# V projected one block ahead, K in token order, attention output copied by VectorE alone, and the first loads regrouped, in a transformer layer on eight cores

### What is the reference?

```python
# x: (16, 2048, 1024); 16 heads of 64
Q = (x @ Wq.T).reshape(b, s, h, hd); K = ...Wk...; V = ...Wv...
scores = jnp.einsum('bshd,bstd->bsht', Q, K) / math.sqrt(hd)   # heads against heads, within ONE token
attn = softmax(scores, axis=-1)
out = jnp.einsum('bsht,bstd->bshd', attn, V).reshape(b, s, dm) @ Wfc.T
x1 = layernorm(x + out)
# feed-forward: a small net (1024 -> 1024 -> 512 -> 256 -> 1, gelu, sigmoid) gives each token one
# coupling c; three cycles of  o = o + c * twist(o);  a global net on the mean of x1 enters c
x2 = layernorm(x1 + ffn(x1))
```

### Which lines change?

The chunks of block 0 are done in the order Q, K, V, and V of block 1 follows at once; from block 1 on the V slots of a block compute V of the next block, and the last block's hold Y chunks. The lags and the number of slots shrink (151 to 147). xT of block 0 and wq, wk, wv come as 14 f32 pieces of 1 MB through four staging buffers on SyncE's queue, and VectorE casts them; before, GpSimd's queue cast them on the way. wfc is loaded behind the first gather of V, w1 in slot 52 to a place of its own. Scores read K in token order within a unit (runs of 8 elements), where they read it with a stride of 4; the eviction of K writes that order, and V's matmuls take every fourth column of xT as weights. V is stored to DRAM in head-major pieces of 128 bytes and gathered in pieces of 512 bytes (before: stored in rows of 2 KB, gathered in pieces of 128 bytes). VectorE copies both halves of the weighted sum. The transposes of x1 move to the next FC slot.

```diff
-LAG_S = 17
-LAG_T = 19
-LAG_FC = 23
-LAG_X = 25
-NSLOT = 151
+LAG_S = 12
+LAG_T = 14
+LAG_FC = 19
+XSLOT = {LAG_FC + 4 * j + (4 if j < NT - 2 else 2): j for j in range(NT)}
+NSLOT = 147
...
             j = (t - LAG_FC) // 4
             add_dense("FC", j, 0, t)
             add_dense("FC", j, 1, t)
+        elif r == 0:
+            for ch in (2 * p, 2 * p + 1):
+                add_dense("QKVV"[ch // 8], ch // 24, ch % 8, t)
         elif r < NB and p in QKV_ORD:
             for ch in (2 * QKV_ORD[p], 2 * QKV_ORD[p] + 1):
-                add_dense("VQK"[ch // 8], r, ch % 8, t)
-        elif r == NB and p in QKV_ORD:
-            for _ in range(F_FIRST[p % 4]):
-                add_dense("YZ"[f // 8], 0, f % 8, t)
-                f += 1
+                if ch < 16:
+                    add_dense("QK"[ch // 8], r, ch % 8, t)
+                elif r + 1 < NB:
+                    add_dense("V", r + 1, ch % 8, t)
+                else:
+                    add_dense("Y", 0, ch % 8, t)
+        elif r == NB and p in QKV_ORD and f < 8:
+            add_dense("Z", 0, f, t)
+            f += 1
...
-    w1 = at("w1", 8192, BF16, 32768)
+    Vp = [at("Vp%d" % i, 1024, BF16, o) for i, o in enumerate(
+        [164096 + 2048 * i for i in range(4)] + [188672 + 2048 * i for i in range(4)])]
+
+    F0 = [at("F0%d" % i, 2048, F32, o) for i, o in enumerate((147712, 155904, 139392, 49152))]
+
+    w1 = at("w1", 8192, BF16, 147712)
...
-    yY = [at("Y0", 4096, F32, 147712), at("Y1", 4096, F32, 98304)]
+    yY = [at("Y0", 4096, F32, 32768), at("Y1", 4096, F32, 98304)]
...
                 o = uu * 512 + g
                 mm = te.matmul(S[u % 2][:, g * 128:(g + 1) * 128],
                                bass.AP(QX, o, [[8192, 72], [4, 128]]),
-                               bass.AP(KX, o, [[8192, 72], [4, 128]]),
+                               bass.AP(KX, uu * 512 + g * 8, [[8192, 72], [32, 16], [1, 8]]),
                                start=True, stop=True)
...
+            if a == 0 and kind in "QK" and c % 2 == 0:
+                te.wait_ge(sCV, (3 if kind == "Q" else 7) + c // 2)
+            if a == 0 and kind == "V":
+                te.wait_ge(sCV, 12 + 2 * (c % 2))
             out = DB[BANK[i]][:, :]
             for k in range(8):
                 if kind == "V":
-                    l = xT[a % 2][:, k * 512 + (c // 2) * 128: k * 512 + (c // 2) * 128 + 128]
+                    l = bass.AP(xT[a % 2], k * 512 + c // 2, [[4096, 128], [4, 128]])
                     r = wv[:, k * 1024 + (c % 2) * 512: k * 1024 + (c % 2) * 512 + 512]
...
                 scores(u)
             if 0 <= ut < NU:
                 transposes(ut)
+            if t in XSLOT:
+                x1_transposes(XSLOT[t])
             for i in d[:1]:
                 dense(i)
...
-            if t >= LAG_X and (t - LAG_X) % 4 == 0 and (t - LAG_X) // 4 < NT:
-                x1_transposes((t - LAG_X) // 4)
...
             a.wait_ge(sDN, i + 1)
             if kind == "V":
                 v = 4 * b + c // 2
-                if v >= 2:
-                    a.wait_ge(dVs[v % 2], 64 * (v // 2))
-                a.activation(Vs[v % 2][:, (c % 2) * 512: (c % 2) * 512 + 512], src, AF.Copy).then_inc(sEV, 1)
+                if v >= 10:
+                    a.wait_ge(dVs[v % 2], 16 * (v // 2 - 2))
+                dst = Vp[v] if v < 8 else Vs[v % 2]
+                a.activation(dst[:, (c % 2) * 512: (c % 2) * 512 + 512], src, AF.Copy).then_inc(sEV, 1)
...
             elif kind == "K":
-                a.activation(bass.AP(Ks, c * 32, [[4096, 128], [256, 16], [1, 32]]),
-                             src.rearrange("p (u t) -> p u t", u=16), AF.Copy).then_inc(sEV, 1)
+                a.activation(bass.AP(Ks, c * 32, [[4096, 128], [256, 16], [8, 4], [1, 8]]),
+                             src.rearrange("p (u i g) -> p u g i", u=16, g=4), AF.Copy).then_inc(sEV, 1)
...
-        def evict_even(u):
-            j = u // 4
-            a.wait_ge(sAV, u + 1)
-            if u % 4 == 0 and j >= 4:
-                a.wait_ge(sDN, IDX[("FC", j - 4, 1)] + 1)
-            a.activation(bass.AP(attT, (j % 4) * 1024 + (u % 4) * 32, [[4096, 64], [8, 4], [128, 8], [1, 8]]),
-                         bass.AP(AVB, 0, [[512, 64], [128, 4], [8, 8], [1, 8]]), AF.Copy).then_inc(sAVe, 1)
...
-            for i in d[:1]:
-                evict(i)
-            if 0 <= ut < NU:
-                evict_even(ut)
-            for i in d[1:]:
+            if t in XSLOT and t < NSLOT - 4:
+                evict_x1(XSLOT[t])
+            for i in d:
...
-        def evict_odd(u):
+        def evict_av(u):
             j = u // 4
-            v.wait_ge(sAVe, u + 1)
+            v.wait_ge(sAV, u + 1)
             if u % 4 == 0 and j >= 4:
                 v.wait_ge(sDN, IDX[("FC", j - 4, 1)] + 1)
+            v.tensor_copy(bass.AP(attT, (j % 4) * 1024 + (u % 4) * 32, [[4096, 64], [8, 4], [128, 8], [1, 8]]),
+                          bass.AP(AVB, 0, [[512, 64], [128, 4], [8, 8], [1, 8]])).then_inc(sAVe, 1)
             v.tensor_copy(bass.AP(attT, 64 * 4096 + (j % 4) * 1024 + (u % 4) * 32,
                                   [[4096, 64], [8, 4], [128, 8], [1, 8]]),
                           bass.AP(AVB, 64, [[512, 64], [128, 4], [8, 8], [1, 8]])).then_inc(sAVo, 1)
...
+        for i in range(14):
+            v.wait_ge(dF[i % 4], 16 * (i // 4 + 1))
+            if i < 2:
+                v.tensor_copy(xT[0][:, i * 2048:(i + 1) * 2048], F0[i % 4][:, :]).then_inc(sCV, 1)
+            else:
+                w = (wq, wk, wv)[(i - 2) // 4]
+                v.tensor_copy(bass.AP(w, (i - 2) % 4 * 256, [[8192, 128], [1024, 8], [1, 256]]),
+                              F0[i % 4][:, :].rearrange("p (k c) -> p k c", k=8)).then_inc(sCV, 1)
...
+            if t - 1 in XSLOT:
+                token_sum(XSLOT[t - 1])
+            if t == 119:
...
+            if b == 1:
+                g.wait_ge(sCV, 14)
+            if b == 2:
+                g.wait_ge(sDN, IDX[("V", 0, 7)] + 1)
+            if b >= 3:
                 g.wait_ge(sDN, IDX[("K", b - 2, 7)] + 1)
             g.dma_start(xT[b % 2][:, :], dxT.ap()[b]).then_inc(dXT[b % 2], 16)
 
...
-        load_x(0)
-        g.dma_start(wv[:, :], dwv.ap()).then_inc(dWA[0], 16)
-        g.dma_start(wq[:, :], dwq.ap()).then_inc(dWA[1], 16)
-        g.dma_start(wk[:, :], dwk.ap()).then_inc(dWA[2], 16)
-        load_x(1)
         g.dma_start(QX[64:72, :], dmu.ap()).then_inc(dMK, 16)
         g.dma_start(KX[64:72, :], dmw.ap()).then_inc(dMK, 16)
         g.dma_start(ident[:, :], did.ap()).then_inc(dID, 16)
...
+        load_x(1)
+        g.wait_ge(dVl[0], 256)
+        g.dma_start(wfc[:, :], dwfc.ap()).then_inc(dWF, 16)
+
         for t in range(NSLOT):
-            if t % 16 == 0 and 2 <= t // 16 + 1 < NB:
-                load_x(t // 16 + 1)
-            if t == 118:
-                g.wait_ge(sDN, IDX[("V", NB - 1, 7)] + 1)
+            if t % 16 == 13 and t // 16 + 2 < NB:
+                load_x(t // 16 + 2)
+            if t == 52:
                 g.dma_start(w1[:, :], dw1.ap()).then_inc(dW1, 16)
...
-            for i in range(4):
-                row = (b % 2) * 512 + (tt * 4 + i) * 4
-                s.dma_start(bass.AP(vD, row * D, [[64 * D, 8], [D, 4], [1, D]]),
-                            Vs[v % 2][i * 32:(i + 1) * 32, :]).then_inc(dVs[v % 2], 16)
+            s.dma_start(bass.AP(vD, (b % 2) * 512 * D + tt * 64, [[4096, 128], [256, 16], [1, 64]]),
+                        (Vp[v] if v < 8 else Vs[v % 2])[:, :].rearrange("p (h d) -> p h d", h=16)
+                        ).then_inc(dVq if b == 1 else dVs[v % 2], 16)
 
         def gather_v(b):
-            s.wait_ge(dVs[0], 128 * (b + 1))
-            s.wait_ge(dVs[1], 128 * (b + 1))
+            if b == 1:
+                s.wait_ge(dVq, 64)
+            else:
+                s.wait_ge(dVs[0], 32 * max(b, 1))
+                s.wait_ge(dVs[1], 32 * max(b, 1))
             if b >= 2:
                 s.wait_ge(sAV, 16 * (b - 1))
             for h in range(16):
-                s.dma_start(bass.AP(V2[b % 2], h * 8 * 4160, [[4160, 8], [64, 64], [1, 64]]),
-                            bass.AP(vD, (b % 2) * 512 * D + (2 * (h % 8) + h // 8) * 64, [[64 * D, 8], [D, 64], [1, 64]])
-                            ).then_inc(dVl[b % 2], 16)
+                s.dma_start(bass.AP(V2[b % 2], h * 8 * 4160, [[4160, 8], [256, 16], [1, 256]]),
+                            bass.AP(vD, (b % 2) * 512 * D + (2 * (h % 8) + h // 8) * 256,
+                                    [[4096, 8], [32768, 16], [1, 256]])).then_inc(dVl[b % 2], 16)
...
+        for i in range(14):
+            if i >= 4:
+                s.wait_ge(sCV, i - 3)
+            if i < 2:
+                src = bass.AP(dxT, i * 2048, [[4096, 128], [1, 2048]])
+            else:
+                src = bass.AP((dwq, dwk, dwv)[(i - 2) // 4], (i - 2) % 4 * 256, [[8192, 128], [1024, 8], [1, 256]])
+            s.dma_start(F0[i % 4][:, :], src).then_inc(dF[i % 4], 16)
```

(122 more changed lines are left out.)

### What did one profiled run look like?

How to read it: one execution, slowest core, us unless ns; L and a number is a source line. 1 busy time by engine, 2 the same in 40 slices (tenths; PEclk the granted TensorE clock), 3 DMA queues, 4 the chain that set the end, 5 groups by cost and what they waited for, 6 DMA issues and landing times.

```text
span 1231.4 us, 22291 instructions; the slowest of 8 cores (1220.0 to 1231.4 us)
## 1 busy us (share of the span) xinstructions
PE 1062.5 (86%) x5936; PEld 528.9 (43%) x5936; DVE 683.6 (56%) x1217; ACT 766.2 (62%) x2066; POOL 178.1 (14%) x389
## 2 busy tenths in 40 slices
PE   0367999998999999999995878999999999999952
PEld 0123555554555555555552444344444444444410
DVE  0000466665666666666664663928475666657485
ACT  0112676775767667677664655767676767677765
POOL 1000000000000000000010001005233250504062
PEclk9778999999999999999997998999999999999977
DMA  9967447655565466764889212011515151513225
GB/s 160 170 104 97 84 124 182 110 129 132 135 180 112 123 139 134 182 110 123 188 159 205 78 70 69 1 30 58 137 35 139 35 137 42 156 47 101 70 103 188
DMA packets 188934, 140.92 MB, mean 114 GB/s; under 512 B 133111, under 2 KB 162039, under 8 KB 186878
## 3 DMA queue, kind: packets, MB, share of 16 engines
q1 hardware_dynamic: 185870, 117.57, 38.4%
q0 software_dynamic: 2944, 21.92, 10.4%
HBM read 94.23 MB, written 50.37 MB: 117 GB/s over the span
## 4 chain that ended last, share of the span: by engine, by line
PE 57%; DVE 12%; issue 11%; DMA 9%; ACT 8%; SPq 1%; DVEq 1%; ACTq 0%; POOL 0%; POOLq 0%
PE D L323 38%; DMA v_scr<-Vs 5%; PE S L345 4%; PE S L242 3%; DVE tmp L831 3%; DMA KX<-Ks 2%; PE AV L270 2%; DMA wv<-wv 2%; PE AV L345 2%; PE T L345 2%; ACT Pe L493 2%; DVE Z L848 2%; PE T L255 2%; ACT h L562 1%; PE X L361 1%
## 5 line engine op out<-in xcount | busy, mean ns | idle before, releaser
L493 ACT ACTIVATE Pe<-S,nm 128x128 bf16<-128x128 f32 x512 | 181.3, 369 | 140.8 <-DVE nm L759 140.5
L323 PE MATMUL D<-xT,w 128*128 128x512 bf16 x768 | 185.6, 381 | 0.7
L323 PE MATMUL D<-wv,xT 128*128 128x512 bf16 x512 | 126.1, 394 | 52.0 <-DMA wv<-wv 28.1
L759 DVE TENSOR_REDUCE nm<-S 128x4 f32<-128x512 f32 x128 | 87.9, 687 | 128.4 <-PE S L242 126.7
L778 DVE CAST attT<-AV 64x256 bf16<-64x256 f32 x128 | 53.5, 418 | 169.2 <-ACT attT L535 168.0
L323 PE MATMUL D<-wfc,attT 128*128 128x512 bf16 x512 | 127.0, 393 | 13.4 <-DVE attT L778 13.4
L345 PE MATMUL S<-h,w 128*128 128x512 bf16 x384 | 115.8, 383 | 24.3 <-ACT h L562 23.9
L323 PE MATMUL D<-xT,wq 128*128 128x512 bf16 x512 | 123.1, 386 | 6.2 <-ACT Vs L505 6.2
L323 PE MATMUL D<-xT,wk 128*128 128x512 bf16 x512 | 119.7, 379 | 0.0
L323 PEld LDWEIGHTS D<-xT,w 128*128 128x128 bf16 x768 | 74.6, 98 | 91.0 <-issue 4.7
L528 ACT ACTIVATE PT<-T 128x512 bf16<-128x512 bf16 x128 | 76.5, 598 | 56.3 <-PE T L255 56.1
(11 more groups left out here) (136 smaller groups left out, 1757.1 us busy)
## 6 DMA issues: line engine op xcount, KB each, us to landing
xr<-xr SPq DMA_DIRECT2D x32, 512.0 KB, 5.6
s_scr<-s SPq DMA_DIRECT2D x32, 512.0 KB, 3.0
sL<-s_scr SPq DMA_DIRECT2D x28, 512.0 KB, 5.1
out<-oT SPq DMA_DIRECT2D x28, 384.0 KB, 4.3
xT<-xT POOLq DMA_DIRECT2D x8, 1024.0 KB, 10.3
v_scr<-Vs SPq DMA_DIRECT2D x128, 64.0 KB
V<-v_scr SPq DMA_DIRECT2D x128, 64.0 KB
QX<-Qs SPq DMA_DIRECT2D x32, 256.0 KB, 4.9
```

What stands on the lines that cost most here:

```text
L323: mm = te.matmul(out, l, r, start=(k == 0), stop=(k == 7))
L493: ins = a.activation(Pe[u % 2][:, g * 128:(g + 1) * 128], S[u % 2][:, g * 128:(g + 1) * 128], AF.Exp, bias=nm[:, j:j + 1], scale=1.0, accu ...
L759: v.tensor_reduce(nm[:, j:j + 4], S[u % 2][:, :].rearrange("p (g t) -> p g t", g=4), AX.X, ALU.max, negate=True).then_inc(sNM, 1)
```

### What were the times without the change?

| | before |
|---|---|
| device time, median of 3 runs | 1238.65 us (1236.28 to 1240.45) |
| the profiled execution | 1232.97 us, span 1231.4 us (slowest of 8 cores; 1220.0 to 1231.4 us) |
| TensorE busy | 1062.5 us (86%) |
| TensorE weight loads | 528.9 us (43%) |
| VectorE busy | 683.6 us (56%) |
| ScalarE busy | 766.2 us (62%) |
| GpSimd busy | 178.1 us (14%) |
| mean granted clock of TensorE by core | 0.955 to 0.959 |
| DMA moved | 140.92 MB, mean 114 GB/s; 133,111 of 188,934 packets under 512 B |

### What did the forecast say?

The prediction took TensorE to bound the attention stage, idle at the front and one late stall. Front 30, stall 13, K's order 20 and idle time 17 sum to 80 us less: 1159 us, range 1120 to 1195.

### Did it help?

Change in run time: -2.4%.

The changed kernel takes 1211.73 us (median of 5) against 1239.35 us for the kernel before beside it: a ratio of 0.9761 (95% interval 0.9725 to 0.9797), 28 us faster by the medians. That is outside the predicted range of 1120 to 1195 us. The profiled execution took 1201.87 us.

A forecast was written before the change was run, and what follows sets the result against it.

The forecast's parts named there:

- the front: Before the first weighted sum: Q and K first in 1 MB pieces, V stored last, gives back about 30 us.
- the stall: Last block's scores waited 12.63 us for K's shuffle while w1 was loading; w1 in slot 52 saves 13 us.
- the steady part: 112 slots of 4.75 us from 119.65 to 651.87 us: 20 us less from K's order, 17 us from idle time.
- the 128-byte pieces: In V's stores: with the f32 loads they might keep the DMA engines busy and end the front 20 us later.
- The two steady terms: Attention slots: K in token order saves 20 us, less idle time at the weighted sum saves 17 us.
- K in token order saves at most 27 us; I count 20: Score matmuls: four fall from 0.45 toward 0.24 us if the stride is the reason; at most 27 us, 20 counted.
- The term of 17 us: Weighted sum's 0.28 us idle mostly goes as ScalarE sheds the attT copy and x1's eviction moves; 112 slots at 0.15 us.
- TensorE should hide: Attention slots: VectorE takes 0.4 us more per slot, which TensorE's work should cover.
- The strongest way to the other side: DMA traffic ends the front 20 us later, VectorE holds slots at 4.75 us: about 1250 us; slower given 0.05.

### Why was the prediction wrong?

The direction was right, the size was not: 80 us were forecast, 28 us were measured, and the time missed the range of 1120 to 1195 us. By the two profiles the kernel gained 16.5 us at the front, 12.8 us where the stall of the last block's first scores had been, and 3.9 us between them, and lost 2.0 us behind them; so the front and the stall make the kernel faster. The main cause of the shortfall lies in the steady part, units 4 to 108 (a unit is the scores of 32 tokens). The prediction took 37 us there: 20 us from K read without a stride and 17 us from idle time before the weighted sum. The profiles show 3.9 us, although two profiles of the same code differ there by 11 us. The step that failed is this one: it added up what TensorE would save and had no term for the waits that ScalarE and VectorE then put in its place.

- **A wait that the sum left out took back most of the gain in the steady part.** In the changed kernel the 1 MB load of the next xT falls into the middle of V's four stores to DRAM. In five of the blocks the stores then landed so late (a median of 9.8 us in one of them, 4.3 us without the load) that ScalarE, with two buffers, waited 25.5 us in all to evict V, and held back the transposed weights (PT) that TensorE needed: TensorE lost 16.9 us. With that load alone moved behind the stores, the wait vanished and the kernel took 1188.65 us, a ratio to the kernel before of 0.9568 in place of 0.9761: 23 us by the medians, 18.6 us of it between units 4 and 108 of the profiles, and a time inside the predicted range. This is the largest loss that the runs isolate. Part of it is TensorE's clock: behind one such wait the granted clock was 0.50, the level of 1.2 GHz, from 500 to 505 us, and TensorE's busy time between units 4 and 108 was 463.5 us with the waits and 458.3 us without them. The kernel before had the wait too, beside a load of the same size, but only 7.7 us of it; why it grew is not shown. It was not the 128-byte pieces, which the prediction named as the danger: with V stored in rows of 2 KB and gathered in 128-byte pieces, as before, the wait was 27.5 us and the time 1212.72 us. The Trainium skill says on the page "DMA: Bandwidth & Descriptors", under "Queues, rings and completion order", that each DMA engine takes turns between the queues that have work for it; the longer landing beside a load on the other queue agrees. The Trainium skill, on the same page, puts the smallest transfer at full rate at 512 bytes ("Specifications"); here the exchange of small pieces between store and gather made no difference to the time.

- **The two steady terms were priced by TensorE's time.** The step "K in token order saves at most 27 us; I count 20" took TensorE's busy time for the slot's time. Four score matmuls did fall from 0.45 to 0.22 us. But K's order as the only change to the kernel before took 1241.98 us against 1243.51 us (ratio 0.9983, interval 0.9937 to 1.0028): TensorE's busy time between units 4 and 108 fell by 15.4 us, and its waits rose by as much, most of it before the weighted sum (11.7 to 22.5 us, now nearly all of it for PT, which ScalarE evicts). In the changed kernel, K read with the stride again cost 0.33 us in four slots and about 0.6% (0.9822 against 0.9761, intervals overlapping): there the term is worth something, but less than half of the 0.92 us (4 x 0.23) that TensorE's time promises for four slots. The term of 17 us took the 0.28 us of idle time read before one weighted sum to stand in most slots. In the kernel before all waits of the weighted sum between units 0 and 112, the stretch that the term was taken over, add up to 12.9 us, so it could not come in full; with the xT load out of the way they fell, between units 4 and 108, from 11.7 to 2.3 us.

- **The steady part's gain hangs on the copy by VectorE alone.** With the copy of the weighted sum shared between ScalarE and VectorE again, all else as changed, the kernel took 1239.88 us, a ratio of 0.998: four slots rose from 18.05 to 19.14 us. So this copy carries as much as the whole measured gain, though the front and the stall contribute beside it; the parts do not add. The run puts two things back at once, ScalarE's share of the work and VectorE's waits for ScalarE's half (145.2 us), and does not separate them. The step that "TensorE should hide" VectorE's extra 0.4 us per slot, a cost put at nothing, was not quite right: between units 4 and 108 the transposes waited 9.3 us for VectorE's normalised weights, where the kernel before shows no such wait. With K strided again and VectorE still copying both halves they waited only 1.5 us, so VectorE's longer work alone does not make the wait. Free of stalls, four slots fell from 18.73 to 18.05 us, about 19 us over 28 groups, where 37 were forecast.

- **The front was mis-sized.** 30 us were forecast, 16.5 us came. The scores do begin 35 us earlier (84.75 against 119.65 us), but the first weighted sum, put at 90 us, came at 112.08 us. The 14 MB were cast by 70.3 us, not 62 us, and V's trip through DRAM took 27 us behind the last matmuls, 15 us having been allowed. TensorE waited 17.6 us for the gather. Its piece sizes are not the reason (16.0 us with the old ones). The trace shows that the issue of its 16 DMAs alone took 9.7 us (from 90.21 us), and that from 99.95 us two loads of 512 KB and a store of V were in flight beside it until it landed at 111.85 us; no run separates these, and the cause stays open.

- **The stall was sized rightly for the wrong reason.** 13 us were forecast and 12.8 us came between units 108 and 112; with w1 as the reason that was luck. w1, which was named, had been issued 48 us before K's shuffle and had landed 17.8 us later. The loads behind it (w2 and the rest) were issued 0.2 us before K's shuffle: with them alone put four slots later the kernel before took 1229.12 us against 1241.57 us (ratio 0.9904, 0.9872 to 0.9936). In the changed kernel K's shuffle is issued 30 us ahead of these loads, because K is computed earlier in the block; that this, and not w1's new place, cured the stall follows from the issue times and was not run by itself.

The strongest way to the other side, slots held at the old 4.75 us and a front 20 us later, did not come. The slots did run at 4.73 us on average from unit 4 to 108 (492.1 / 104), but through the xT load and not through VectorE: with that load moved they ran at 4.55 us (473.5 / 104).

### What carries over to other kernels?

Price a saving on an engine by the length of the slot with every engine's queue in it, not by that engine's busy time: one saving may be worth nothing until another is made, as K's order was (0.9983 alone). Before pricing an idle time by one row, add up all of its kind. When transfers are regrouped, list which of them are then in flight together, with how many buffers behind each; moving a prefetch with slots to spare away from a store with two buffers was worth 23 us. For a wait on a DMA, look at what was issued within a microsecond of it, and whether the load that you blame has landed, before blaming the largest load nearby.

### What did the runs show of the hardware?

A score matmul of 128 columns had a record of 296 ns (median) with K read at a stride of 4 bf16 elements and 218 ns with K in runs of 8. The timeline shows 0.45 us and 0.22 us for four of them, with Q, the other operand, at its stride of 4 in both. After the wait of 17.6 us for V the granted clock stood at 0.50 (110 to 115 us), the level of 1.2 GHz, and the next eight matmuls held the chain for 3.39 us, where later ones held it for 1.73 us (start us, us, what):

```profile
112.67 3.39 PE D L338 x8
...
116.51 1.73 PE D L338 x8
```
